# One transformer layer: a root for each half of the tokens, joined first weights, and idle matmuls in another place

### What does this kernel compute?

```python
def _layernorm(x, axis=-1, eps=1e-05):
    m = jnp.mean(x, axis=axis, keepdims=True)
    v = jnp.var(x, axis=axis, keepdims=True)
    return (x - m) / jnp.sqrt(v + eps)
...
        q = x @ Wq                                     # 16 heads of 64
        kv = x @ Wkv                                   # one head of keys, one of values
        k, v = jnp.split(kv, 2, axis=-1)
...
        q = apply_rope(pos, q)
        k = apply_rope(pos, k)
        q = q * scale
        sim = jnp.einsum('bhid,bjd->bhij', q, k)
...
    x = x + _L0_attn_ref(_layernorm(x, axis=-1), L0_attn_Wq, L0_attn_Wkv, L0_attn_Wo)
    x = x + _L0_ffn_ref(_layernorm(x, axis=-1), ...)   # 8 experts, the best 2 of each token
```

### Which lines change?

- The root is taken for each half by itself. The first half's is refined on VectorE as before; the second half's is refined on GpSimd by four instructions, each of which waits for the one before, ahead of GpSimd's part of the first rotation. The tables and values of the second half wait for a semaphore of their own.
- The weights of keys and values (96 KB) and those of the first four heads' queries (128 KB) come in one transfer, in the place of the first of two. The keys' projection now waits for both.
- The eight matmuls at the start read a tile of ones that VectorE writes as its first instruction, in place of the identity from GpSimd. They no longer wait for the identity.
- Four more such matmuls stand between the turning of the first queries and the wait for the first score's inputs.

```diff
-WARM_UP = 8
+WARM_UP, QUERIES_FILL = 8, 4
...
+        warm = sb("warm", [P, P])
...
-        wq = sb("wq", [P, H * DH])
-        wkv = sb("wkv", [P, 3 * DH])
+        first_w = sb("first_w", [P, 7 * DH])
+        wkv = first_w[:, 0:3 * DH]
+        late_wq = sb("late_wq", [P, (H - 4) * DH])
+        wq = [first_w[:, 3 * DH:] if c == 0 else late_wq[:, (c - 1) * 2 * P:c * 2 * P] for c in range(COUPLES)]
...
@@ SyncE @@
-            sp.dma_start(wkv[:, :], wkv_dram).then_inc(wkv_loaded, 16)
-            sp.dma_start(wq[:, 0:4 * DH], wq_dram[:, 0:4 * DH]).then_inc(wq_loaded[0], 16)
+            sp.dma_start(first_w[:, :], first_w_dram).then_inc(first_w_loaded, 16)
...
@@ GpSimd @@
-            roots(0, slice(0, NT), 1)
+            def refine_late_roots():
+
+                at = tiles(1)
+                var, b, root = (norm_tmp[0][:, m, at] for m in (0, 1, 2))
+                pool.wait_ge(root_ready, 2)
+                pool.tensor_tensor(b, root, root, ALU.mult).then_inc(late_root_step, 1)
+                pool.wait_ge(late_root_step, 1)
+                pool.tensor_tensor(b, b, var, ALU.mult).then_inc(late_root_step, 1)
+                pool.wait_ge(late_root_step, 2)
+                pool.tensor_scalar(b, b, -0.5, 1.5, ALU.mult, ALU.add).then_inc(late_root_step, 1)
+                pool.wait_ge(late_root_step, 3)
+                pool.tensor_tensor(rstd[0][:, at], root, b, ALU.mult).then_inc(late_rstd_ready, 1)
+
+            for a in range(HALVES):
+                roots(0, tiles(a), a + 1)
+            refine_late_roots()
             rotate(0)
...
@@ VectorE @@
             def scale_table(a):
...
-                dve.wait_ge(rstd_ready, 1)
+                dve.wait_ge(late_rstd_ready if a else rstd_ready, 1)
...
+            nc.vector.memset(warm[:, :], 1.0).then_inc(warm_ready, 1)
             for k in range(2):
                 nc.vector.memset(row_inv[k][:, :], 1.0).then_inc(inv_cleared, 1)
             for a in range(HALVES):
                 row_stats(0, tiles(a))
                 variances(0, tiles(a))
+                guard_variances(0, tiles(a))
                 centre(tiles(a))
-            guard_variances(0, slice(0, NT))
-            refine_roots(0, slice(0, NT), 1)
-            scales(0, slice(0, NT)).then_inc(rstd_ready, 1)
+            refine_roots(0, tiles(0), 1)
+            scales(0, tiles(0)).then_inc(rstd_ready, 1)
             scale_table(0)
...
@@ ScalarE, copy_values(a) @@
-                act.wait_ge(rstd_ready, 1)
+                act.wait_ge(late_rstd_ready if a else rstd_ready, 1)
...
@@ TensorE @@
+            def fill(count):
+                for _ in range(count):
+                    nc.tensor.matmul(psum[:, 0, 0:P], warm[:, :], warm[:, :], start=True, stop=True)
+
+            pe.wait_ge(warm_ready, 1)
+            fill(WARM_UP)
             pe.wait_ge(ident_ready, 2)
-
-
-            for _ in range(WARM_UP):
-                nc.tensor.matmul(psum[:, 0, 0:P], ident[:, :], ident[:, :], start=True, stop=True)
             turn_tokens(0)
-            pe.wait_ge(wkv_loaded, 16)
+            pe.wait_ge(first_w_loaded, 16)
             project_keys(0)
-            pe.wait_ge(wq_loaded[0], 16)
             project_queries(0)
             turn_tokens(1)
             turn_keys(0)
-            pe.wait_ge(wq_loaded[1], 16)
+            pe.wait_ge(wq_loaded[0], 16)
             project_queries(1)
             project_keys(1)
             transpose_queries(0)
+            fill(QUERIES_FILL)
             pe.wait_ge(k_ready, 1)
             pe.wait_ge(q_ready, 1)
```

More of the change, by code:

```diff
@@ L87, in wait_reuse, with layer @@
         engine.wait_ge(semaphore, count)
-def layer(nc, x_dram, wkv_dram, wq_dram, wo_dram, gate_dram, down_drams, rope_dram, inv_dram, out_dram):
+def layer(nc, x_dram, first_w_dram, wq_dram, wo_dram, gate_dram, down_drams, rope_dram, inv_dram, out_dram):
     with ExitStack() as ctx:
@@ L220, in layer @@
         rope_scaled, rstd_ready = sem("rope_scaled"), sem("rstd_ready")
-        wq_loaded = [sem(f"wq_loaded{k}") for k in range(3)]
-        wkv_loaded, wo_loaded, gate_loaded = (sem(n) for n in ("wkv_loaded", "wo_loaded", "gate_loaded"))
+        late_root_step, late_rstd_ready = sem("late_root_step"), sem("late_rstd_ready")
+        wq_loaded = [sem(f"wq_loaded{k}") for k in range(2)]
+        first_w_loaded, wo_loaded, gate_loaded = (sem(n) for n in ("first_w_loaded", "wo_loaded", "gate_loaded"))
         expert_loaded = {n: sem(n + "_loaded") for n in names}
@@ L225, in layer @@
         ident_ready, order_ready, power_ready = sem("ident_ready"), sem("order_ready"), sem("power_ready")
+        warm_ready = sem("warm_ready")
         mask_ready = sem("mask_ready")
@@ L257, in _ @@
             sp.dma_start(x[:, 0:2, :], x_dram[0:2 * P, :].rearrange("(i p) d -> p i d", p=P)).then_inc(x_loaded[0], 16)
-            sp.dma_start(wkv[:, :], wkv_dram).then_inc(wkv_loaded, 16)
-            sp.dma_start(wq[:, 0:4 * DH], wq_dram[:, 0:4 * DH]).then_inc(wq_loaded[0], 16)
+            sp.dma_start(first_w[:, :], first_w_dram).then_inc(first_w_loaded, 16)
             sp.dma_start(rope[:, 1, :, :, :], rope_dram[:, 1, :, :, :]).then_inc(rope_loaded[1], 16)
-            sp.dma_start(wq[:, 8 * DH:], wq_dram[:, 8 * DH:]).then_inc(wq_loaded[2], 16)
+            sp.dma_start(late_wq[:, 4 * DH:], wq_dram[:, 4 * DH:]).then_inc(wq_loaded[1], 16)
             sp.dma_start(wo[:, :, :], wo_dram.rearrange("(g p) d -> p g d", p=P)).then_inc(wo_loaded, 16)
@@ L365, in _ @@
                 if r == COUPLES + 1:
-                    roots(1, tiles(0), 2)
+                    roots(1, tiles(0), 3)
             def second_mask(a):
@@ L385, in _ @@
             second_mask(0)
-            roots(1, tiles(1), 3)
+            roots(1, tiles(1), 4)
             mask_inputs(1)
@@ L744, in _ @@
                 if r == COUPLES + 1 and s == 3:
-                    refine_roots(1, tiles(0), 2)
+                    refine_roots(1, tiles(0), 3)
                     normalise(tiles(0))
@@ L775, in _ @@
             hide(0, 2)
-            refine_roots(1, tiles(1), 3)
+            refine_roots(1, tiles(1), 4)
             hide(0, 3)
@@ L932, in _ @@
             act.dma_start(rope[:, 0, :, :, :], rope_dram[:, 0, :, :, :]).then_inc(rope_loaded[0], 16)
-            act.dma_start(wq[:, 4 * DH:8 * DH], wq_dram[:, 4 * DH:8 * DH]).then_inc(wq_loaded[1], 16)
+            act.dma_start(late_wq[:, 0:4 * DH], wq_dram[:, 0:4 * DH]).then_inc(wq_loaded[0], 16)
             load_table(ACT.Exp)
@@ L1010, in project_queries @@
                     last = nc.tensor.matmul(projected[r][:, l * 2 * P:(l + 1) * 2 * P], xnT[:, i * P:(i + 1) * P],
-                                            wq[:, c * 2 * P:(c + 1) * 2 * P], start=True, stop=True)
+                                            wq[c], start=True, stop=True)
                 last.then_inc(q_in_psum, 1)
@@ L1018, in project_keys @@
                     last = nc.tensor.matmul(kv_ps[a][:, l, :, :].rearrange("p m d -> p (m d)"),
-                                            xnT[:, i * P:(i + 1) * P], wkv[:, :], start=True, stop=True)
+                                            xnT[:, i * P:(i + 1) * P], wkv, start=True, stop=True)
                 last.then_inc(kv_in_psum, 1)
@@ L1268, in _ @@
                 if r == 1 and s == 0:
-                    pe.wait_ge(wq_loaded[2], 16)
+                    pe.wait_ge(wq_loaded[1], 16)
                 if s == 0 and 1 <= r < ROUNDS - 1:
@@ L1382 @@
     attention = {
-        "wkv": np.concatenate([wk, wk_rot, wkv[:, DH:]], axis=1), "wq": wq, "wo": wo, "gate_w": gate_w.T,
+        "first_w": np.concatenate([wk, wk_rot, wkv[:, DH:], wq[:, :4 * DH]], axis=1), "late_wq": wq[:, 4 * DH:],
+        "wo": wo, "gate_w": gate_w.T,
     }
```

### What does the profiler show before the change?

How to read it: one execution, slowest core, us unless ns; L and a number is a source line. 1 busy time by engine, 2 the same in 40 slices (tenths; PEclk the granted TensorE clock), 3 DMA queues, 4 the chain that set the end, 5 groups by cost and what they waited for, 6 DMA issues and landing times.

```text
span 137.2 us, 2799 instructions; the slowest of 8 cores (134.5 to 137.2 us)
## 1 busy us (share of the span) xinstructions
PE 124.4 (91%) x892; PEld 105.5 (77%) x892; DVE 97.7 (71%) x361; ACT 88.5 (64%) x241; POOL 37.9 (28%) x64
## 2 busy tenths in 40 slices
PE   5856779696998999999999999999999999999992
PEld 5635668575796877897798789779789998999881
DVE  0768879559696987969896668865337897369923
ACT  3214997867878889999778789689614771079010
POOL 5026901504118063062209900000542000640000
PEclk9999689999999999999999999999999999999999
DMA  3699300020201102002001100200110000000001
GB/s 108 189 306 296 105 2 5 23 56 1 76 5 45 32 4 76 5 1 76 2 1 41 43 0 1 79 5 1 40 37 5 0 0 0 0 0 5 19 22 41
DMA packets 9343, 6.02 MB, mean 44 GB/s; under 512 B 1264, under 2 KB 8432, under 8 KB 9328
## 3 DMA queue, kind: packets, MB, share of 16 engines
q1 hardware_dynamic: 8768, 5.45, 13.4%
q10 hardware_dynamic: 560, 0.39, 1.1%
HBM read 5.54 MB, written 0.29 MB: 43 GB/s over the span
## 4 chain that ended last, share of the span: by engine, by line
PE 65%; DVE 12%; DMA 10%; issue 4%; SPq 3%; POOL 3%; ACT 2%; DVEq 0%; ACTq 0%; POOLq 0%
PE psum L1089 12%; PE psum L1073 10%; PE psum L1130 7%; PE psum L1132 7%; PE psum L1131 7%; PE psum L1059 6%; DMA inv_wide<-inverses 5%; PE psum L1061 5%; PE psum L1099 3%; DVE probs L536 3%; PE psum L1041 2%; DMA x<-in_x 2%; DMA inverses<-inv_turned 2%; SPq L272 2%; ACT probs L864 2%
## 5 line engine op out<-in xcount | busy, mean ns | idle before, releaser
L864 ACT ACTIVATE probs<-probs,neg_max 128x128 f32<-128x128 f32 (+3 forms) x64 | 35.3, 555 | 7.3 <-DVE neg_max L536 7.2
L536 DVE CUSTOM_DVE_ANT_0 probs<-psum,mask 128x128 f32<-128x128 f32 (+3 forms) x64 | 28.7, 487 | 9.5 <-PE psum L1061 9.2
L1059 PE MATMUL psum<-k_hi,q_split 128*128 128x256 f32 (+2 forms) x64 | 23.6, 378 | 2.4 <-DVE q_split L487 1.4
L873 ACT ACTIVATE probs_T<-psum 128x256 f32<-128x256 f32 (+3 forms) x32 | 22.2, 694 | 4.3 <-PE psum L1073 4.0
L1073 PE MATMUL psum<-ident,probs 128*128 128x128 f32 x160 | 23.0, 275 | 0.4 <-ACT probs_T L873 0.3
L1089 PE MATMUL psum<-probs_T,v 128*64 128x256 f32 (+1 forms) x192 | 20.6, 352 | 0.0
L1061 PE MATMUL psum<-k_lo,q_split 128*128 128x256 f32 (+2 forms) x64 | 20.5, 331 | 0.0
L1073 PEld LDWEIGHTS psum<-ident,probs 128*128 128x128 f32 x160 | 18.7, 142 | 2.3 <-issue 1.1
L1089 PEld LDWEIGHTS psum<-probs_T,v 128*64 128x64 f32 x192 | 12.4, 136 | 7.1 <-issue 2.0
L1059 PEld LDWEIGHTS psum<-k_hi,q_split 128*128 128x128 f32 x64 | 12.6, 197 | 5.3 <-issue 3.7
L316 POOL TENSOR_TENSOR q_rot<-q_cos,q_sin 128x256 f32<-128x256 f32 x6 | 4.4, 727 | 36.2 <-DVE q_sin L477 36.2
(11 more groups left out here) (167 smaller groups left out, 266.7 us busy)
## 6 DMA issues: line engine op xcount, KB each, us to landing
inv_wide<-inverses SPq DMA_DIRECT2D x16, 128.0 KB, 3.1
wo<-in_wo SPq DMA_DIRECT2D x1, 512.0 KB, 9.7
inverses<-inv_turned SPq DMA_DIRECT2D x32, 1.0 KB
wq<-in_wq SPq DMA_DIRECT2D x1, 256.0 KB, 5.8
w_gate<-in_w_gate SPq DMA_DIRECT2D x1, 256.0 KB, 8.1
w_up<-in_w_up SPq DMA_DIRECT2D x1, 256.0 KB, 8.3
b_gate<-in_b_gate SPq DMA_DIRECT2D x1, 256.0 KB, 8.5
b_up<-in_b_up SPq DMA_DIRECT2D x1, 256.0 KB, 8.2
```

The source lines that it names most:

```text
L536: nc.vector.tensor_tensor_reduce(out=probs[s][:, h, 0:(i + 1) * P], in0=scores(n)[:, h, 0:(i + 1) * P], in1=mask[:, S - (i + 1) * P:], sca ...
L864: nc.scalar.activation(at, at, ACT.Exp, bias=neg_max[:, s, h:h + 1], scale=-1.0, accum_out=row_sum[:, s, h:h + 1]).then_inc(exp_done, 1)
L873: nc.scalar.activation(probs_T[r % 2][:, 2 * p:2 * p + 2, 0:i + 1, l * P:(l + 1) * P], turned(m).rearrange("p h (j q) -> p h j q", q=P), A ...
L1059: nc.tensor.matmul(out, q, k_hi[:, 0:seen_keys(i)], start=h == 0 or not together, stop=False, skip_group_check=True)
```

### How long did it take before?

| | before |
|---|---|
| time, median of 3 runs (range) | 138.97 us (138.69 to 139.11) |
| the profiled execution: time; span of its slowest core | 139.06 us; 137.2 us |
| spans of its 8 cores | 134.5 to 137.2 us |
| busy share of the span, slowest core: TensorE, VectorE, ScalarE, GpSimd | 91%, 71%, 64%, 28% |
| mean granted TensorE clock, cores 0 to 7 | 1.000, 1.000, 0.963, 0.988, 1.000, 1.000, 0.987, 0.988 |
| chain that ended last: TensorE, VectorE, DMA, waiting for nothing that shows | 65%, 12%, 10%, 4% |

### What was predicted before the run?

It took the kernel's start to be a chain of short steps, not a busy engine: 1.0 us from the shorter chain and 0.4 us from the clock give 138.97 - 1.4 = 137.6 us, range 136.7 to 138.9 us.

### What happened to the run time?

The edit saved 1.4% of the run time.

| | before | after |
|---|---|---|
| time, median (range) | 139.04 us (138.69 to 140.19), 4 runs | 137.12 us (136.98 to 137.63), 4 runs |
| ratio, 95% interval | | 0.9855 (0.9816 to 0.9895) |
| the profiled execution: time; span of its slowest core | 139.06; 137.2 us | 137.22; 135.4 us |
| spans of the 8 cores | 134.5 to 137.2 us | 133.6 to 135.4 us |
| first `q_cos` on VectorE, mean of 8 cores (lowest to highest) | 9.86 us (9.30 to 10.22) | 8.80 us (8.07 to 9.84) |

The kernel is 1.9 us faster by the medians; the ratio, 0.9855, is formed over the fast runs alone and need not equal the quotient of the medians. In a second comparison the same two kernels gave 0.9884 (0.9844 to 0.9925), 1.4 us by the medians.

What follows compares the result with a forecast made beforehand.

Steps and rivals of the forecast that it cites:

- the wait of 1.23 us: VectorE idle at 7.74 us for GpSimd's power of all four tiles' variances; claimed to go, for about 0.1 us more VectorE work.
- The second half's root and refinement on GpSimd: Second half's power and refinement, claimed to land while GpSimd is idle until about 11 us, so off the path.
- The joined load: Keys' matmuls, started at 6.19 us, claimed to start 0.7 us later, waiting for joined weights; takes back at most 0.2 us.
- the 6.9 us estimated: Landing of the joined weights, claimed no later than the queries' did, 7.40 us, and estimated at 6.9 us.
- Sum of the first effect: Chain ahead of the first score: 1.23 - 0.1 - 0.1 = 1.0 us earlier.
- The clock: Filler closes most of TensorE's 1.45 us idle before the first score, avoiding clock 0.50; up to 0.8 us, counted 0.4 us.
- An earlier start reaches the end: Later TensorE is busy 39.87 of 40 us, so an earlier start should carry through to the kernel's end.
- The way to a slower kernel: Clock falls while TensorE idles before projections, filler exceeds its gap; costs 1.5 to 2 us, ends at 139.7; slower 0.11.
- The filler of 1.8 us that exceeds its gap: Ahead of the first score: filler at the warm-up's pace about 1.8 us long, exceeding the gap of 1.45 us.

### Why was the prediction right, and in which steps it wasn't?

The measured 137.12 us (138.97 or 139.04 before) lies in the range of 136.7 to 138.9, half a microsecond below the 137.6 us forecast. **The cause of the gain is that two waits that stood side by side ahead of VectorE's first `q_cos` were both shortened: the one root for all four tiles, and the late landing of the first queries' weights.** The first `q_cos` comes at 9.86 us on average before and at 8.80 us after. With the earlier root alone it came at 9.73 us and the time was 0.9969 of before; with the joined transfer alone at 9.68 us and 0.9988; with the whole change but the weights in two transfers again at 10.20 us and 0.9973. With both, and without the filler, it was 8.94 us and 0.9891. Alone, neither is worth anything that these runs can resolve; together they carry about 1.1% of the 1.2 to 1.45%. One part of the change isn't separated from the two: the warm-up matmuls, which now start 0.3 us earlier. They aren't enough for the gain, as the kernel with two transfers has them.

Point by point:

- **The first half's root runs while VectorE is at the second half, and the wait of 1.23 us goes: right.** GpSimd took it from 4.68 to 5.48 us on the slowest core after, and VectorE's first refining step moved from 7.74 us on the slowest core of before to 6.09 us on that of after, with no wait ahead of it. GpSimd's power of two columns took 0.80 us where that of four took 1.04.
- **The second half's root and refinement on GpSimd lie off the path: right.** The four small instructions ran from 6.80 to 7.84 us, and what needs them began at 11.50 us.
- **The joined load delays the keys by 0.7 us and "takes back at most 0.2 us": the step that failed, in its sign.** The keys' matmuls started at 6.12 us on the mean of the cores before and at 6.19 us after, so next to nothing was lost. And the load gained: the prediction took the start at 7.40 us, read on one core, for the landing of the queries' weights on all. In the trace of before these matmuls begin at 7.6 to 8.04 us on five of the eight cores, late by the landing, by the keys' half pace or by both, and take up to 2.08 us. On six cores that was hidden because the root was as late; on two `q_cos` already waited 0.34 and 0.42 us for them. Once the root is early, they are the last wait. With the earlier root the first `q_cos` came at 9.73 us with two transfers and at 8.94 us with the joined one (and the earlier warm-up). The whole change with two transfers had it 1.4 us later than with the joined one, in part because the clock fell to 0.50 during these matmuls on six cores. The joined transfer landed at 6.1 us on the mean (5.3 to 6.8), earlier than the 6.9 us estimated, and the queries' matmuls follow the keys' without a pause.
- **Sum of the first effect, 1.0 us: right in size (1.06 us), in part by luck, as two terms that it lacked nearly cancelled.** VectorE's first refining step came 1.49 us earlier on the mean of the cores (7.55 and 6.06 us), 0.26 more than the wait, as the first tokens landed at 3.50 us instead of 3.74. (All five profiles with the joined transfer have them at 3.5 to 3.6 us on the mean, the four with two transfers at 3.7 to 3.9; no run separates whether the joining does it.) Against that, three cores lost 0.82 us each to the wait for the queries' projection, 0.31 us on the mean. Nor did the prediction see that the earlier root needs the earlier weights.
- **The clock, counted at 0.4 us, up to 0.8 us on a core with a fall: right in kind, too large as a mean, not settled in the time.** With the filler none of 40 profiled cores had the clock fall behind the first score, without it 11 of 32 had. On the slowest core before, the stretch with the fall took 0.6 us more than on cores without one. The mean of the 8 cores shrank by 0.41 us in that stretch, but 0.26 of this comes from one core on which the clock fell at 11.3 us, ahead of the idle time that the filler fills; the falls that the prediction meant make 0.16 us. The filler alone gave 0.9973 (0.9935 to 1.0011), and the change without it 0.9891 against 0.9855 and 0.9884 with it. So its share of the time is somewhere from nothing to half a microsecond: on the mean of the 8 cores' spans the change without the filler (three runs) was 1.30 us below the kernel before beside it, and the change with it (four runs) 1.31 us.
- **An earlier start reaches the end: right.** From the third `q_cos` on the cores took 105.77 us before and 106.04 us after; 0.27 us went back.
- **The way to a slower kernel** foresaw the half pace of the projections, and it came: two cores of eight ran both in 1.6 and 1.9 us instead of 0.9 and 1.03, a third the queries' alone; the three had their first score at 14.0 to 14.3 us and became the slowest. The reason given, a fall of the clock in the idle time, holds for the third at most, where a clock of 0.50 is recorded from 7.6 us on. The other two had not left the half pace since their first matmul. It was no loss against before, as there too three cores ran both at that pace and a fourth the queries' alone, mostly hidden by the late root. The filler of 1.8 us that exceeds its gap did not come: it took 1.06 us on every core and left 0.56 us of idle time.
- **The half microsecond below the forecast** was, as far as the traces tell, chance: 0.42 us came from a stretch with a wait for the transfers of the softmax inverses, and the same kernel had that stretch 0.63 us longer in the second comparison, in which the change was worth 1.4 us by the medians, the forecast number.

### What carries over to other kernels?

Ahead of a join, look at all inputs and not only at the one that ended the wait: the distance to the second latest, on every core, is the most that the first can give. Where a change shortens one of two waits of equal length it shows nothing until the other is shortened too, so neither should be rejected on a measurement of its own. In a kernel that is timed by its slowest core, read such distances on all cores, as the core picked for the page may be one where the second wait is short.

### What did the runs show of the hardware?

- The place in the queue weighed more than the bytes. On the mean of 8 cores 224 KB in one transfer landed 4.8 us after the issue; cut in two, the first 96 KB took 3.8 us and the 128 KB issued behind them 6.3 us; on the core with the longest wait 3.1 and 6.9 us. Behind the joined transfer the next on its queue, 128 KB, was as late, 6.0 us on the mean. The page "DMA: Bandwidth & Descriptors" of the Trainium skill, section "Queues, rings and completion order", says that each DMA engine takes turns between the queues that have work for it. The landings agree in so far as on that core the transfers issued third on both queues were late together (6.9 and 7.0 us), but no run here separates that from other causes.
- TensorE ran at half pace in stretches in which the profile grants it 1.00. The projection of the first queries took 1.91 us on core 2 after, with 1.00 recorded, 2.07 us on a core with 0.50 recorded, and 1.03 us on others. The eight warm-up matmuls took 3.78 us in 16 records, which began 0.21 us apart, and the four fillers 1.06 us in 8, 0.13 us each, all with 1.00 recorded. The page "TensorE: Matmul & The Clock Gate" of the Trainium skill, section "What's actually happening", says that "the default state is throttled, and activity releases the throttle"; the durations agree: on every core of the nine profiles the second to the thirteenth warm-up record began 0.21 us apart, and on the cores that sped up later records of this size began 0.11 us apart. In the first 10 us the durations, not the recorded clock, tell the pace.
- Two kinds of half pace look alike in the projection of the first queries, 1.9 to 2.1 us on 33 of the 72 profiled cores. On 23 the keys ahead of it ran at half pace, too, with 1.00 recorded: these cores had not sped up since their first matmul. On the other 10 the keys ran at full pace, and a fall to 0.50 is recorded between 7.5 and 8.6 us, nine times of ten with TensorE having waited for the queries' weights just before.
- Four instructions on GpSimd, each waiting for the one before and working on two columns, started every 0.28 us or so (6.80, 7.08, 7.38, 7.65 us); VectorE's four on the same amount started every 0.20 us (6.09, 6.28, 6.47, 6.68).
